# A graph-attention and cross-attention kernel on eight cores: first tile masked in three parts, small TensorE work moved

### Which function is being tuned?

```python
h = relu(layernorm(x))                                # x [2048, 256]
hw = h @ W; s1 = hw @ attn[:256]; s2 = hw @ attn[256:]
e = leaky_relu(s1[:, None] + s2[None, :], 0.2)
e = where(adj > 0, e, -9e15)                          # adj [2048, 2048]
x = x + elu(softmax(e, axis=1) @ hw)                  # layer 0

hs = layer_norm(relu(layernorm(x))) * scale + bias    # keys and values
ht = layer_norm(h_target) * scale + bias              # queries, no part of layer 0
q, k, v = ht @ Wq + bq, hs @ Wk + bk, hs @ Wv + bv    # 8 heads of 32
probs = softmax(where(adj != 0, q @ k.T / sqrt(32), -1e30))
ht = layer_norm(ht + (probs @ v) @ Wo + bo)
out = x + ht + gelu(ht @ W1) @ W2
```

### Which lines change?

- The mask of the first row tile (2048 columns, one instruction) becomes three instructions of 1024, 512 and 512 columns, each taking the least of the one before. The first is issued ahead of the last two `low_pair` copies, the others behind them; `mask_edges(1)` comes after all three, where it stood ahead of the whole mask.
- `spread_group(2)` and `copy_row(2)` go ahead of the last pair.
- TensorE gets five identity products ahead of the first turned half, and projects the queries between the two turned halves of the first tile, no longer ahead of both. ScalarE's copy of the turned targets moves behind the first half's exponential.
- The values of the last tile pair are projected ahead of stage C's loop, no longer behind the first two turned chunks.
- In the third round of scores head 1 is computed behind the turn of the last tile's rows, not ahead of it.
- Near the end `scale_and_shift(1)` goes ahead of `low_hidden(0, 0)`.

```diff
@@ -112,6 +112,7 @@
         edge_least, less_max, total, total_inv = (sb(n, [P, NT]) for n in ("edge_least", "less_max", "total", "total_inv"))
         bstats, bmv = sb("bstats", [P, 2, NT, 6]), sb("bmv", [P, 2, NT, 2])
         total_parts = sb("total_parts", [P, PARTS])
+        first_least = sb("first_least", [P, 2])
         floor_var, own_var, brstd, less_bmean = (sb(n, [P, NT]) for n in ("floor_var", "own_var", "brstd", "less_bmean"))
 
 
@@ -188,7 +189,7 @@
         A_att, A_weights, A_stats, A_aggr, A_var, A_root, A_shift, A_first_normed, A_normed, A_turned, A_hT, A_proj, A_high, A_low, A_scores, A_spread, A_row = sems(
             "A_att A_weights A_stats A_aggr A_var A_root A_shift A_first_normed A_normed A_turned A_hT A_proj A_high A_low A_scores A_spread A_row")
 
-        B_mask, B_least, B_leaky, B_exp, B_T, B_a, B_b, B_av = sems("B_mask B_least B_leaky B_exp B_T B_a B_b B_av")
+        B_mask, B_first, B_least, B_leaky, B_exp, B_T, B_a, B_b, B_av = sems("B_mask B_first B_least B_leaky B_exp B_T B_a B_b B_av")
 
         E_sum, E_inv, E_straight, E_bent, E_step, E_root, E_normed, E_turned, E_rows_a, E_rows_b, E_k, E_key, E_v, E_value = sems(
             "E_sum E_inv E_straight E_bent E_step E_root E_normed E_turned E_rows_a E_rows_b E_k E_key E_v E_value")
@@ -484,9 +485,13 @@
 
             def turn_weights(t, h):
                 if tile(t):
-                    if t == 0:
+                    if t == 0 and h == 0:
                         pe.wait_ge(A_high, PAIRS)
                         pe.wait_ge(A_low, PAIRS)
+                        pe.wait_ge(A_row, NT // XG)
+                        keep_warm(pa[:, 1, 0:D], 5)
+                    if t == 0 and h == 1:
+                        project_queries()
                     pe.wait_ge(B_exp, exped(t, h))
                     after(pe, B_a, part(t - 1, h))
                     after(pe, B_b, part(t - 1, h))
@@ -638,12 +643,11 @@
             project_pair(5)
             spread_group(1)
             project_pair(6)
+            spread_group(2)
             project_pair(7)
-            spread_group(2)
             spread_group(3)
             spread_lift()
             turn_targets()
-            project_queries()
 
             for s in range(-3, NT):
                 turn_weights(s, 0)
@@ -664,11 +668,12 @@
             pe.wait_ge(E_bent, NT - 1)
             pe.wait_ge(E_straight, NT - 1)
             keep_warm(pa[:, 0, 0:D], 4)
-            score_heads(2, (0, 1), apart=True)
+            score_heads(2, (0,), apart=True)
             turn_rows(NT - 1)
-            score_heads(2, (2, 3), apart=True)
+            score_heads(2, (1, 2, 3), apart=True)
             project_keys(LAST)
             score_heads(3, range(QUAD), apart=True)
+            project_values(LAST)
 
             def turn_context_rows(t):
 
@@ -742,8 +747,6 @@
                 if n == UNITS:
                     turn_post(0)
                 turn_probs(n, 0)
-                if n == 0:
-                    project_values(LAST)
                 score_round(n + LEAD_ROUNDS)
                 if real(n - 1):
                     weigh_values(n - 1, 2)
@@ -818,11 +821,9 @@
             high_pair(5)
             copy_row(1)
             high_pair(6)
+            copy_row(2)
             high_pair(7)
-            copy_row(2)
             copy_row(3)
-            act.wait_ge(Q_turned, 1)
-            act.copy(flat(targetT[:]), pt[:, 1, :]).then_inc(Q_copied, 1)
 
 
             def high_weights(t, h):
@@ -908,6 +909,8 @@
             bend_scores(0)
             bend_part(0)
             exponentiate_part(0)
+            act.wait_ge(Q_turned, 1)
+            act.copy(flat(targetT[:]), pt[:, 1, :]).then_inc(Q_copied, 1)
             bend_part(1)
             high_weights(0, 0)
             exponentiate_part(1)
@@ -1074,10 +1077,19 @@
                     dve.wait_ge(adj_loaded[NT + t], 16)
                     dve.tensor_scalar(mask[:, t, :], adj_in[:, (NT + t) % ADJ_SLOTS, :], 0, MASKED, ALU.is_equal, ALU.mult).then_inc(own_masked, 1)
 
+            def mask_first_scores(piece):
+
+                first, end, rows = ((0, 2 * BANK, 2), (2 * BANK, 3 * BANK, 3), (3 * BANK, 4 * BANK, 4))[piece]
+                at = slice(first, end)
+                dve.wait_ge(B_mask, 1)
+                dve.wait_ge(A_row, rows)
+                if piece:
+                    dve.wait_ge(B_first, piece)
+                dve.tensor_tensor_reduce(edge[:, 0, at], s2_row[:, at], edge_mask[:, 0, at], 1.0, first_least[:, piece - 1:piece] if piece else HIGHEST, ALU.add, ALU.min,
+                                         first_least[:, piece:piece + 1] if piece < 2 else edge_least[:, 0:1]).then_inc(B_least if piece == 2 else B_first, 1)
+
             def mask_scores(t):
-                if tile(t):
-                    if t == 0:
-                        dve.wait_ge(A_row, NT // XG)
+                if tile(t) and t:
                     dve.wait_ge(B_mask, t + 1)
                     after(dve, B_T, part(t - SLOTS, PARTS - 1))
                     dve.tensor_tensor_reduce(edge[:, t % SLOTS, :], s2_row[:], edge_mask[:, t % 2, :], 1.0, HIGHEST, ALU.add, ALU.min,
@@ -1246,11 +1258,13 @@
             target_normed()
             low_pair(5)
             mask_edges(0)
+            mask_first_scores(0)
             low_pair(6)
             low_pair(7)
+            mask_first_scores(1)
+            mask_first_scores(2)
 
             mask_edges(1)
-            mask_scores(0)
             mask_edges(2)
             mask_scores(1)
             lift_key_value_weights(0)
@@ -1323,8 +1337,8 @@
 
 
             sum_and_centre(1)
+            scale_and_shift(1)
             low_hidden(0, 0)
-            scale_and_shift(1)
             low_hidden(0, 1)
             low_post(1)
             low_hidden(1, 0)
```

### What did one profiled run look like?

One profiled execution on the slowest core, in us unless ns is written; L12 is line 12 of the kernel. 1 busy time (PEld: TensorE's weight loads), 2 busy tenths in 40 slices (PEclk: granted clock), 3 DMA queues, 4 the chain that ended last, 5 costly groups with the idle time before them and its releaser, 6 DMA issues.

```text
span 297.2 us, 6446 instructions; the slowest of 8 cores (293.6 to 297.2 us)
## 1 busy us (share of the span) xinstructions
PE 278.7 (94%) x2442; PEld 240.2 (81%) x2442; DVE 239.3 (81%) x522; ACT 216.7 (73%) x359; POOL 77.2 (26%) x113
## 2 busy tenths in 40 slices
PE   7889949999999999999999999998999999989886
PEld 5678739989999999999999999755566666677676
DVE  3597899999999899898998867687897988945532
ACT  3435498997988899888998883328768878698441
POOL 3135400432233302333023331060099900002020
PEclk9979998999999999999999999999999999999999
DMA  6999483660441344413440000000600000000001
GB/s 137 233 261 341 150 294 129 201 240 18 161 143 42 141 154 161 143 46 136 158 161 0 2 0 2 0 1 11 273 3 2 3 2 0 2 2 1 3 0 38
DMA packets 7649, 28.22 MB, mean 95 GB/s; under 512 B 1089, under 2 KB 3649, under 8 KB 5058
## 3 DMA queue, kind: packets, MB, share of 16 engines
q1 hardware_dynamic: 7618, 27.80, 28.5%
HBM read 27.54 MB, written 0.26 MB: 94 GB/s over the span
## 4 chain that ended last, share of the span: by engine, by line
PE 77%; DVE 8%; ACT 6%; issue 4%; DMA 3%; SPq 1%; DVEq 0%; ACTq 0%
PE pa L510 28%; PE pt L418 11%; PE pq L418 9%; PE pq L599 6%; PE pa L614 5%; PE pq L447 4%; PE pt L542 4%; PE pt L556 3%; DMA x_in_rows<-in_x 3%; PE pa L730 2%; PE pq L710 2%; DVE ring L1173 2%; PE pa L580 1%; ACT edge L841 1%; ACT weight_a L832 1%
## 5 line engine op out<-in xcount | busy, mean ns | idle before, releaser
L510 PE MATMUL pa<-proj_a,weight_a 128*128 128x256 f32 x256 | 75.5, 295 | 0.8 <-DVE weight_b L1090 0.5
L510 PE MATMUL pa<-proj_b,weight_a 128*128 128x256 f32 x256 | 72.8, 284 | 0.0
L510 PE MATMUL pa<-proj_a,weight_b 128*128 128x256 f32 x256 | 72.7, 284 | 0.0
L510 PEld LDWEIGHTS pa<-proj_a,weight_a 128*128 128x128 f32 x256 | 49.4, 193 | 2.8 <-issue 2.8
L510 PEld LDWEIGHTS pa<-proj_b,weight_a 128*128 128x128 f32 x256 | 49.5, 194 | 0.0
L510 PEld LDWEIGHTS pa<-proj_a,weight_b 128*128 128x128 f32 x256 | 49.4, 193 | 0.0
L1090 DVE TENSOR_TENSOR weight_b<-pq,weight_a 128x1024 fp32r<-128x1024 f32 x32 | 39.2, 1225 | 6.7 <-ACT weight_a L832 6.3
L971 ACT ACTIVATE ring<-ring,least 128x1024 f32<-128x1024 f32 x32 | 37.0, 1156 | 7.3 <-DVE least L1173 7.3
L373 POOL TENSOR_TENSOR brstd<-own_var,minus_half 128x1 f32<-128x1 f32 x16 | 8.8, 552 | 121.6 <-DVE own_var L1121 121.6
L418 PE MATMUL pq<-ident,edge 128*128 128x128 f32 x256 | 33.9, 276 | 4.4 <-ACT edge L853 4.1
L418 PE MATMUL pt<-ident,ring 128*128 128x128 f32 x256 | 35.1, 279 | 1.9 <-ACT ring L971 1.1
(11 more groups left out here) (174 smaller groups left out, 518.5 us busy)
## 6 DMA issues: line engine op xcount, KB each, us to landing
adj_in<-in_adj SPq DMA_DIRECT2D x18, 1024.0 KB, 5.5
x_tile<-in_x SPq DMA_DIRECT2D x16, 128.0 KB, 2.2
w<-in_W SPq DMA_DIRECT2D x2, 1024.0 KB, 7.9
x_in_rows<-in_x SPq DMA_DIRECT2D x3, 512.0 KB, 10.2
x_in_rows<-in_x SPq DMA_DIRECT2D x2, 256.0 KB, 3.3
key_value<-in_Wkv SPq DMA_DIRECT2D x1, 512.0 KB, 12.5
last_rows<-in_late_rows SPq DMA_DIRECT2D x1, 512.0 KB, 5.6
w<-in_W SPq DMA_DIRECT2D x1, 256.0 KB, 5.4
```

Source lines behind the costliest of these rows:

```text
L510: last = pe.matmul(pa[:, t % 2, 0:D], weights[:, h, k * P:(k + 1) * P], rows[:, j, :], start=(j == 0 and i == 0), stop=(j == NT - 1 and i ...
```

### What were the times without the change?

| | us |
|---|---|
| time, median of 3 runs (lowest, highest) | 300.53 (298.43, 320.13) |
| the profiled execution, its own time | 299.01 |
| its span on the slowest core (all cores) | 297.2 (293.6 to 297.2) |
| granted TensorE clock, mean by core | 0.988 to 0.994 |

### What was expected?

It took VectorE, TensorE and ScalarE as all nearly full from 48.2 to 66 us, so the slowest's gain counts; 0.7 + 0.4 + 1.0 = 2.1 us off 300.5 gave 298.4 us, between 296.0 and 300.8.

### Faster or slower?

The kernel now needs 1.3% less time.

| | before | after |
|---|---|---|
| time, median (lowest to highest), us | 300.56 (298.43 to 320.13) | 295.36 (294.94 to 296.94) |
| ratio after to before, 95% interval | | 0.9867 (0.9824 to 0.9911) |
| profiled execution: its time, span of its slowest core, us | 299.01, 297.2 | 296.94, 295.1 |
| profiled execution: mean span of the 8 cores, us | 295.6 | 292.9 |

The ratio is 4.0 us of 300.5 (2.7 to 5.3), where 2.1 us were forecast.

What follows compares the result with a forecast made beforehand.

Steps and rivals of the forecast that it cites:

- The second seam: Start of stage C: turn of the last rows 0.4 us earlier, next scores 1.0 us earlier.
- an earlier turn of the last rows: Start of stage C: the turn waits behind head 1's product though its input has ended; worth 0.4 us.
- the last values moved into idle time: Start of stage C: values ahead of the turns fill about 1.1 us of idle TensorE; next scores 1.0 us earlier.
- The swap near the end: Near the kernel's end: the swapped order was counted as zero.
- The first seam: Start of stage B, VectorE and ScalarE handing TensorE the first tile: VectorE's 0.3 + 0.4 = 0.7 us survives to 66 us.
- the first tile's least 1.4 us earlier: Start of stage B: mask's first part fits VectorE's waits, one mask conversion moves behind; least about 1.4 us earlier.
- the sum: "off 300.5": Whole kernel: 0.7 + 0.4 + 1.0 = 2.1 us off 300.5, so 298.4 us.
- one stretch in which TensorE ran at half its clock: Start of stage B: 2.3 us at 1.2 GHz should go, with queries and identity products in the lull.
- VectorE's reordered list: Start of stage B: VectorE's later list is only reordered and gains about 0.3 us.
- VectorE's wait ahead of its second low-part copy: Start of stage B: the end of TensorE's half clock ends this wait of 0.41 us.
- The three parts cost more than forecast: Start of stage B: the first tile's mask in three parts costs about 0.45 us more.
- The way it might end slower: Splitting and copy hold up VectorE and ScalarE; TensorE falls to half clock in a later lull on the path: about 302.5 us.

### Why the prediction came out right in direction and short in size

**The second seam, the start of stage C, did what the forecast said.** It held that the reordering at the start of stage C is worth 0.4 (an earlier turn of the last rows) + 1.0 (the last values moved into idle time) = 1.4 us. With those edits alone, the stretch from the end of stage B to the fifth round's mask fell from 16.07 us to 14.56, by 1.51; the values' move alone gave 1.17 and the head order the other 0.34. In the whole change it fell by 1.35. The swap near the end, counted as zero, was zero: the last 91.3 us are the same in both kernels.

**The first seam, the start of stage B, came near by luck.** It was forecast at 0.7 us and gave 1.0 in the whole change (the stretch from the first mask conversion to the end of stage B went from 160.5 to 159.5 us on the middle core). The forecast had the first tile's least 1.4 us earlier, but let only 0.7 reach the end of the stage, since VectorE's list is full. Measured, ScalarE took it up 1.1 us earlier on the four cores with a quick first mask conversion, and stage B ended 1.2 us earlier there; on the three with a slow one it was 0.5 and 0.5. So too much was expected of the mask in three parts, and nearly all that it gave reached the end of stage B. With the first seam's edits alone, 0.16 us of it came back at the start of stage C.

**The step that failed is the sum: "off 300.5".** It took what a typical core gains (2.1 us; measured 1.0 + 1.35 = 2.35) for what the slowest of eight gains (4.0). It costed one stretch in which TensorE ran at half its clock, seen on the one core read, and left out those that strike some cores only. In the kernel before these are of two kinds:

- At the start of stage B. Of the 32 cores in the four traced kernels that keep this seam as it was, 12 had a mean clock of 0.76 or less from 36 to 50 us and needed 161.0 to 162.8 us to the end of stage B, against 160.3 to 160.5 for the other 20. In the four traced kernels with TensorE's lulls filled, or the mask split, none of 32 cores had one.
- At the start of stage C. With the old order 9 of 32 cores lost 1.5 us there, two of them 3.0. On all nine the clock fell between 199.7 and 202.3 us, about where the first chunks are turned; the two had another stretch from about 195 us. With TensorE's gap ahead of the turned chunks filled, by the values or by identity products, none of 32 had the later kind; one, in the kernel after, had the earlier kind and lost 1.5 us.

Windows of before, core 0, around the start of stage C:

```profile
196.00:200.00 4.00, 2.97 (x16) 1.61 (x15) 3.77 (x11) 2.13 (x5) 0.03 (x1) 1.00 0.00 0
200.00:204.00 4.00, 3.89 (x24) 3.67 (x24) 1.49 (x5) 1.69 (x5) 0.00 (x0) 0.61 0.02 4
```

The same windows of the kernel with only stage C's edits, core 2:

```profile
196.00:200.00 4.00, 4.00 (x27) 2.71 (x27) 3.34 (x11) 2.37 (x5) 0.00 (x0) 1.00 0.00 0
200.00:204.00 4.00, 3.97 (x43) 2.64 (x44) 3.19 (x10) 4.00 (x8) 0.00 (x0) 1.00 0.23 47
```

TensorE was busy 2.97 of 4 us and then fell to 0.61; with the gap filled it was busy 4.00 and kept 1.00. What strikes about one core in four seldom spares all of eight: with 9 in 32, all eight escape in about (23/32)^8 = 7 of 100 executions (an estimate from the counts, as if cores were independent).

The timed executions show the same, by the mean clock of a core over its whole span. Of 344 core records of before, 157 had 0.993 or 0.994 and took 294.8 us on average; 143 had 0.987 to 0.989 and took 296.0; 34 had 0.977 and took 298.9, and one of these was the slowest core in 23 of 43 executions. After, 30 of 32 records had 0.999 or 1.000 and took 292.5 us. Between the least disturbed cores the gain is thus 2.3 us, as the stretches of the traces have it. The mean of the slowest cores went from 298.0 to 293.8: it stood 3.2 us above those least disturbed cores before and 1.4 after.

The Trainium skill, page "TensorE: Matmul & The Clock Gate", section "Part 1: The HAM clock gate (the "warmup" mystery)", says that the clock is gated at half rate or full rate by how busy TensorE has been lately, and that where it switches varies from run to run. By that rule, the traces agree: levels of 0.50 and 1.00, and cores that run the same program differ.

So the main cause of the 4.0 us: 2.35 us are waits taken out at the two seams, the larger part (1.35) at the start of stage C, mostly by putting the last values where TensorE idled. The remainder, 1.65 us by subtraction, I put down to half-clock stretches that no longer strike the slowest core; the timed records give 1.8 us for it (3.2 - 1.4). No kernel took these stretches away with nothing else changed, and the interval of the ratio is 1.3 us wide either way. The values' move alone showed 1.2 us in the mean of cores but nothing clear in the slowest. In the profiled executions, where both slowest cores were slow ahead of stage B, the gain was the 2.1 us that were forecast.

**The terms of the first seam were wrong one by one.** The forecast gave 0.3 us to VectorE's reordered list and let the end of the half clock free 0.4 us of VectorE's wait ahead of its second low-part copy. With the mask split alone and the half clock still there on seven cores, that wait was gone and stage B ended 0.6 us earlier: the earlier first tile takes the wait out, without the clock. In that kernel the one core at full clock needed 160.0 us to the end of stage B, and three at half clock with a first mask conversion about as slow 160.1 to 160.2, so the clock gave 0.1 us at most there. With the identity products and the moved queries too, the quick cores went from 159.6 or 159.7 to 159.3; which of these edits did it is not shown. What the clock gives without the split mask stays open: with TensorE kept busy and nothing else changed a typical core gained nothing (160.6 us against 160.3 to 160.5), but the products themselves held up the second turned half by 1.2 us.

**The three parts cost more than forecast.** 0.45 us was the extra cost by the columns. The first part alone took 0.7 to 0.9 us longer than the 1.26 us that its 1024 columns make. VectorE's waits hide part of that; how much of the seam's gain it cost is not shown. See the last section.

**The way it might end slower**, a later lull at half clock on the path at 302.5 us, did not come: from 60 to 180 us the clock was 1.00 on all eight cores before and after. One core of after had a half-clock stretch on the path, at 194 us, and lost 1.5 us by it.

### What carries over to other kernels?

Where a time is that of the slowest of eight cores, read the granted clock and the same stretch on all cores, not on the one that the page shows: what strikes a quarter of the cores strikes at least one of eight nearly always. Fill a lull of TensorE with work that must be done anyhow, as the last values here (1.2 us off, and one core in 24 disturbed in the three traced kernels that have them there); identity products in the same place kept the clock as well but cost 1.0 us, since they were longer than the gap. So were the eight between the first tile's turned halves (3.65 us), which held up the second half by 1.2 us. A filler that overruns its gap hides what the clock is worth, so size it by the gap first.

### What did the runs show of the hardware?

A half-clock stretch can cost next to nothing. With the mask split alone, three cores with a mean clock of 0.88 from 36 to 50 us needed 160.1 to 160.2 us to the end of stage B, and the one core with 1.00 needed 160.0; their first conversions took 2.2 to 2.3 us and 2.1. A longer one costs: with the old order, cores with 0.88 needed 160.3 to 160.5 us, and those with 0.76 or less lost 0.6 us or more against them, mostly 0.8 to 1.2.

VectorE and GpSimd held each other up. After, core 1, timeline:

```profile
25.57 3.63 POOL L352 TENSOR_TENSOR target_rows<-target_rows,affine_rows 128x512 f32<-128x512 f32 x2 [0.92 <-DVE target_rows L1172]
26.85 1.22 DVE L1073 TENSOR_SCALAR edge_mask<-adj_in 128x2048 bf16<-128x2048 int32 x1
28.10 2.17 DVE L1088 CUSTOM_DVE_ANT_0 edge<-s_row,edge_mask 128x1024 f32<-128x1024 f32 x1
29.28 1.90 POOL L354 TENSOR_TENSOR targets<-target_rows,node 128x512 f32<-128x512 f32 x1
```

On this core GpSimd's pair took 3.63 us and the mask conversion beside it 1.22; on core 5 of the same run the pair took 2.61 and the conversion 2.10. The first mask part took 2.17 us here, and GpSimd's product behind it 1.90, where before, without that part, it took 1.04 on core 7. Each time one of the two is about 0.9 us late. That matches an exclusive turn, which the Trainium skill, page "SBUF — State Buffer", section "SBUF: two separate sides", describes: VectorE and GpSimd share a pair of ports, held for a whole instruction while the other waits, and a VectorE instruction with two inputs in SBUF, as the mask has, is one that takes it. The trace agrees by these durations; no run here took GpSimd's work away. It goes with the result: of the cores of after, the four with the quick conversion (1.22 us) reached the end of stage B in 159.3 us, the three with the slow one (2.1) in 160.0; in the old order, with a mean clock of 0.88, both kinds took 160.3 to 160.5.
